# One-key attention: the front of each group placed eight steps earlier relative to its scores

**Trace summary.** One profiled execution on the slowest core, in us unless ns is written; L12 is line 12 of the kernel. 1 busy time (PEld: TensorE's weight loads), 2 busy tenths in 40 slices (PEclk: granted clock), 3 DMA queues, 4 the chain that ended last, 5 costly groups with the idle time before them and its releaser, 6 DMA issues. The chain is left out here.

```text
span 1593.1 us, 30935 instructions
## 1 busy us (share of the span) xinstructions
PE 1268.5 (80%) x11215; PEld 937.3 (59%) x11215; DVE 1050.3 (66%) x2055; ACT 770.6 (48%) x1433; POOL 512.0 (32%) x467
## 2 busy tenths in 40 slices
PE   4998677888763359999999828892788876899997
PEld 2665456676652349999999727742454442555664
DVE  5998669887645556666666475556676766577554
ACT  4777446666533324444444322034254546666743
POOL 2223159887852025555455301052011111000000
PEclk9999788888765569999999955556799999999999
DMA  7775285455407213222322180003443330342230
GB/s 268 247 244 205 90 143 111 94 106 85 65 2 309 116 54 94 91 90 91 105 93 77 44 326 13 2 1 64 121 78 64 68 48 2 106 134 69 73 127 27
DMA packets 100045, 165.09 MB, mean 104 GB/s; under 512 B 14902, under 2 KB 63802, under 8 KB 98620
## 3 DMA queue, kind: packets, MB, share of 16 engines
q1 hardware_dynamic: 90876, 138.20, 31.0%
q0 software_dynamic: 8640, 24.65, 4.9%
q10 hardware_dynamic: 384, 0.26, 0.1%
HBM read 110.61 MB, written 52.30 MB: 102 GB/s over the span
## 5 line engine op out<-in xcount | busy, mean ns | idle before, releaser
L1781 POOL TENSOR_TENSOR r_siml<-r_sim,r_simh 128x512 f16<-128x512 f32 x128 | 156.2, 1241 | 34.3 <-ACT r_simh L1692 33.7
L2684 DVE TENSOR_REDUCE q_mx<-q_pS 128x4 f32<-128x512 f32 x128 | 87.6, 686 | 63.3 <-PE q_pS L2570 62.8
L2967 ACT ACTIVATE q_ex<-q_pE 128x512 f32<-128x512 f32 x128 | 75.7, 598 | 104.6 <-PE q_pE L2591 104.6
L1087 POOL DMA_INDIRECT expert_results<-mt_yout,m_deliver x78 | 77.6, 995 | 149.3 <-ACT mt_yout L1175 137.3
L1692 ACT ACTIVATE r_simh<-r_sim 128x512 f16<-128x512 f32 x128 | 79.9, 627 | 88.4 <-DVE r_sim L1555 81.7
L1120 PE MATMUL mt_pU<-mt_xh,m_w 128*128 128x256 f16 x624 | 116.2, 274 | 1.5 <-DVE mt_xl L1205 1.5
L1120 PE MATMUL mt_pV<-mt_xh,m_w 128*128 128x256 f16 x624 | 115.6, 274 | 0.0
L1555 DVE TENSOR_TENSOR r_sim<-r_pS,r_causal 128x512 f32<-128x512 f32 x128 | 86.8, 682 | 36.5 <-PE r_pS L1467 36.1
L1079 POOL DMA_INDIRECT mt_xin<-token_rows,m_fetch x78 | 86.6, 1110 | 68.1 <-POOLq L778 44.7
L1131 PE MATMUL mt_pY<-m_w,mt_hh 128*128 x624 | 106.4, 273 | 1.0 <-DVE mt_hl L1219 1.0
L3245 PE MATMUL s_pY<-s_w,s_hh 128*128 128x256 f16 x576 | 99.9, 273 | 8.3 <-DVE s_hl L3465 6.9
(11 more groups left out here) (587 smaller groups left out, 3733.9 us busy)
## 6 DMA issues: line engine op xcount, KB each, us to landing
s_spread_share<-shares SPq DMA_DIRECT2D x32, 512.0 KB, 6.0
a_pf<-in_L_ffn_W SPq DMA_DIRECT2D x24, 512.0 KB, 6.4
m_w<-split_w SPq DMA_DIRECT2D x6, 2048.0 KB, 22.2
split_w<-a_ph SPq DMA_DIRECT2D x24, 256.0 KB, 3.8
split_w<-a_pl SPq DMA_DIRECT2D x24, 256.0 KB, 4.3
r_kstack<-k_bounce SPq DMA_DIRECT2D x48, 128.0 KB, 4.2
r_qstack<-q_bounce SPq DMA_DIRECT2D x48, 128.0 KB, 5.3
q_Q<-m_bounce SPq DMA_DIRECT2D x24, 256.0 KB, 6.7
```

What stands on the lines that cost most here:

```text
L1087: pool.indirect_dma_start(results[:, :], bass.IndirectOffsetOnAxis(ap=deliver[:, at:at + 1], axis=0), yout[n % 2][:, a, :], None).then_inc ...
L1781: pool.tensor_tensor(siml[n % RING][:, :], sim[n % SIMS][:, :], simh[n % RING][:, :], ALU.subtract)\
L2684: dve.tensor_reduce(mx[:, at:at + UNIT], pS[n % 2][:, :, :], AX, ALU.max).then_inc(s["taken"], 1)
L2967: act.activation(ex[n % RING][:, :], pE[n % 2][:, :], ACT.Exp, scale=ATT).then_inc(s["exp"], 1)
```

**Starting point.**

| what | us |
|---|---|
| time, median of 3 | 1594.52 (1591.56 to 1595.14) |
| the profiled execution's own time | 1594.87 |
| span of the profiled execution | 1593.1 |
| matrix engine (PE) busy | 1268.5 (80%) |
| vector engine (DVE) busy | 1050.3 (66%) |
| scalar engine (ACT) busy | 770.6 (48%) |
| first and last `measure` product start | 1116.7 and 1330.1 |
| first and last `score` product start | 1134.5 and 1345.7 |

**Computes.**

```python
def _L1_xattn_ref(q, k, v, Wq, bq, Wk, bk, Wv, bv):
    B, S, D = q.shape                       # 32, 128, 256
    qp = (q @ Wq + bq).reshape(B, 16, S, 16)
    kp, vp = k @ Wk + bk, v @ Wv + bv
    att = jnp.einsum('bhsd,btd->bhst', qp, kp) * (1.0 / math.sqrt(D))
    att = jax.nn.softmax(att, axis=-1)
    out = jnp.einsum('bhst,btd->bhsd', att, vp)
    return out.transpose(0, 2, 1, 3).reshape(B, S, D)
...
x = x + _L1_xattn_ref(_layernorm(x, axis=-1), ctx_1024, ctx_1024, ...)
```

**Change tried.** Every operation of the front is given by its distance in steps from its group's first score, through a new helper `due`, and every distance is 8 more than it was, from the statistics to the load of the stacked queries; the loads of the context keep their place. The list of steps begins one group earlier (-4 in place of -3).

```diff
-            for i in range(-3, NG):
+            for i in range(-4, NG):
                 for u in range(UNITS):
                     run(i, u)
+        def due(i, u, at):
+            g, rest = divmod(i * UNITS + u - at, UNITS)
+            return g if rest == 0 and 0 <= g < NG else None
...
-                    g = i + 2
-                    if 0 <= g < NG:
-                        if u == 4 and g + 1 < NG:
-                            load_context(g + 1)
-                        if u == 11:
-                            store_q(g)
-                        if u == 13:
-                            load_q(g)
+                    g = due(i, u, -44)
+                    if g is not None and g > 0:
+                        load_context(g)
+                    g = due(i, u, -29)
+                    if g is not None:
+                        store_q(g)
+                    g = due(i, u, -27)
+                    if g is not None:
+                        load_q(g)
...
-                        if u in (1, 2):
-                            turn_rows(g, u - 1)
-                        if u in (7, 8):
-                            project_q(g, u - 7)
-                        if u == 11:
-                            project_k(g)
-                        if u == 12:
-                            project_v(g)
+                    for a in range(DC):
+                        g = due(i, u, -39 + a)
+                        if g is not None:
+                            turn_rows(g, a)
+                        g = due(i, u, -33 + a)
+                        if g is not None:
+                            project_q(g, a)
+                    g = due(i, u, -29)
+                    if g is not None:
+                        project_k(g)
+                    g = due(i, u, -28)
+                    if g is not None:
+                        project_v(g)
...
-                        if u in (1, 2, 3, 6):
-                            rs.rows(dve, X, g, (1, 2, 3, 6).index(u))
-                        if u == 7:
-                            rs.combine(dve, g)
+                    for b, at in enumerate((-55, -54, -53, -50)):
+                        g = due(i, u, at)
+                        if g is not None:
+                            rs.rows(dve, X, g, b)
+                    g = due(i, u, -49)
+                    if g is not None:
+                        rs.combine(dve, g)
...
```

More of the change, by code:

```diff
@@ L2743, in step @@
                         finish(m)
-                    g = i + 3
-                    if 0 <= g < NG:
-                        if u in (1, 2, 3, 6):
-                            rs.rows(dve, X, g, (1, 2, 3, 6).index(u))
-                        if u == 7:
-                            rs.combine(dve, g)
[L2750 to L2760, removed]
@@ L2761, in step @@
-                    if (i, u) == (-2, 15):
-                        dve.memset(whole(Q[2]), 0.0).then_inc(cleared[2], 1)
[L2763 to L2770, removed]
+                    for b, at in enumerate((-55, -54, -53, -50)):
+                        g = due(i, u, at)
+                        if g is not None:
+                            rs.rows(dve, X, g, b)
@@ new lines, in step @@
+                    g = due(i, u, -49)
+                    if g is not None:
+                        rs.combine(dve, g)
+                    for b, at in enumerate((-45, -45, -42, -41)):
+                        g = due(i, u, at)
+                        if g is not None:
+                            norm(g, b)
+                    if i * UNITS + u == -41:
+                        split.low(dve)
+                        dve.wait_ge(s["bias_high"], 2)
+                        dve.scalar_tensor_tensor(rows[ONES:ONES + 1, :], bias[ONES:ONES + 1, :], SCALE,
+                                                 bias16[ONES:ONES + 1, :], ALU.mult, ALU.subtract)\
+                           .then_inc(s["bias_low"], 1)
@@ new lines, in step @@
+                    if i * UNITS + u == -25:
+                        dve.memset(whole(Q[2]), 0.0).then_inc(cleared[2], 1)
+                    for a in range(DC):
+                        g = due(i, u, -35 + a)
+                        if g is not None:
+                            low(g, a)
+                        g = due(i, u, -31 + a)
+                        if g is not None:
+                            q_low(g, a)
+                    g = due(i, u, -27)
+                    if g is not None:
+                        k_low(g)
@@ L2980, in step @@
                         keep(m)
[L2981 to L2992, removed]
+                    for a in range(DC):
+                        g = due(i, u, -37 + a)
+                        if g is not None:
+                            rows_high(g, a)
+                        g = due(i, u, -32 + a)
+                        if g is not None:
+                            q_high(g, a)
+                    g = due(i, u, -28)
+                    if g is not None:
+                        k_high(g)
+                    g = due(i, u, -27)
+                    if g is not None:
+                        take_v(g)
+                        if g == 0:
+                            clear(1)
                     if (i, u) == (NG - 2, 0):
@@ L3038, in step @@
                 def step(i, u):
-                    if 0 <= i + 3 < NG and u == 8:
-                        power_of_var(i + 3)
+                    g = due(i, u, -48)
+                    if g is not None:
+                        power_of_var(g)
                     if (i, u) == (NG - 2, 5):
```

**Estimate beforehand.** The matrix engine, issuing in order, was taken as the limit mid-stage. Waits 19.5, half clock 10.5 and idle start 5 made 35 us, less 6: 29 us, from 1594.5 to 1566 us, 8 in 10 between 1557 and 1580.

**After the run.** The edit saved 1.7% of the run time.

The kernel after takes 1564.89 us (median of 4, 1564.36 to 1567.04), the one before 1593.04 us (median of 4, 1591.38 to 1595.14). The ratio is 0.9825, 95% interval 0.9808 to 0.9843: 28 us less. The profiled execution after took 1564.36 us, its span is 1562.6 us.

The account below looks back on a forecast made before the run.

Parts of the forecast that it names:

- The main cause: Each group's first measuring product waits for the stacked queries: claimed to hold the matrix engine 19.5 us in seven waits.
- All seven waits go: At each first measuring product: some 13 us more load lead against 2 to 4 us waits, so 19.5 us saved.
- 1.5 us of half clock behind each wait: First few us after each of seven waits: matrix engine at half clock, 1.5 us lost each, 10.5 us saved.
- 5 us from the idle 7.45 us ahead of the first group: Before the first group: the second group's query projection fills the matrix engine's idle wait for the load, gaining 5 us.
- 6 us taken off for the end and for new waits: Deducted 6 us: early routing work binds the vector engine at the end, swallowing the last group's share; small waits surface.
- The other side: Moved loads queue beside the next stage's weight load, delaying maxima: 5 us a group, 1600 us; slower by over 0.2%: 0.02.

**Why the prediction was right.**

The forecast was 1566 us, within 1557 to 1580; measured were 1564.89. The direction and the main cause were right, and so was the size within its range. That the number came within 1.1 us was luck: the sum had 29 us of gain in this stage, which gained 24.5, and the rest of the measured 28 us lies outside the stage and is not explained. Two terms of the sum, the half clock and the work moved into the idle start, were too large.

**The main cause.** Before, each group's first measuring product waited for its stacked queries to come back from DRAM: seven waits of 2.1 to 4.1 us, 19.5 us in total, and behind most of them some us at half clock. After, there is none. That these waits are what the time was lost to is shown by the kernel before with a third of that load left out and nothing moved: it took 1569.28 us where the full one took 1595.44 in the same round, a gain of 24 to 26 us against the 28 of the change. The same third left out of the kernel after brought nothing (1566.49 us).

**All seven waits go.** Right. The trace after has no wait for the queries, and a middle group takes 23.7 us in place of 27.4.

**1.5 us of half clock behind each wait.** Right where it was read, in the middle groups: busy time 23.18 to 21.66 us with the granted clock from 0.94 to 1.00. The row that it was estimated from (0.96 over 25 us) ends 1.8 us behind a wait and so holds only the start of the half clock; over a whole group the clock was 0.94. Over the stage the term was mis-sized: 10.5 us were summed, and from the first turned rows to the last score the matrix engine's busy time fell from 195.1 to 187.8 us, 7.3 us. The first group alone gave 3.7 us (25.04 to 21.36, the clock from 0.82 to 0.96), and together with the second to fifth and the seventh 10.7. But the sixth had a clock of 1.00 already in spite of its wait of 3.12 us, the work that moved from it to the start of the stage cost 1.3 us more there, and the last fifteen steps lost 2.0 us, at a clock of 0.74 in place of 0.90 behind the same wait of 1.91 us for the exponentials.

**5 us from the idle 7.45 us ahead of the first group.** This step failed as it was put. The second group's query projection did move there, but it waited 4.80 us for the low half of its rows (`q_xl`) and then ran at half clock, so the first measuring product came 24.9 us after the first turned rows in place of 21.9, and the first score 43.1 in place of 39.8:

```profile
1101.19 2.05 PE L2531 MATMUL q_pP<-q_natural,q_xn 128*128 128x128 f32 x16 [1.69 <-DVE q_xn L2735]
1108.04 0.61 PE L2513 MATMUL q_pP<-q_ones,q_bias_rows 128*128 128x512 f16 x1 [4.80 <-DVE q_xl L2740]
...
1113.67 0.39 PE L2575 MATMUL q_pS<-q_KM,q_Q 128*128 128x128 f16 x4
```

The moved work paid where it was taken away: in the sixth group, which now lacks half of a front (174 matrix instructions in place of 197), 26.7 us became 20.7, 3.0 us less than a middle group after. The two, 3.3 us lost and 3.0 won, nearly balance, where the prediction had 5 us of gain.

**6 us taken off for the end and for new waits.** Right in kind, about right in size. The last fifteen steps took 1.8 us longer (17.7 to 19.5). From the first turned rows on, the matrix engine's idle time fell by 17.3 us (55.6 to 38.3) where the eight waits for the load, 26.9 us, had gone: 9.6 us of other idle surfaced, the wait for the vector engine's split rows (2.9 to 7.9 us) and for its maxima (3.2 to 8.2 us) above all. The 4.80 us ahead of the first group are among them. The seventh group, said to be bound by the vector engine, still gained 2.7 us.

**Summed on the trace.** Idle 17.3 and busy 7.3 us less make the 24.5 us (rounded) of the stage. The medians differ by 28 us, with an interval of 25 to 31. The start of the stage lay anywhere in 6 us over eight profiles, and 3.3 us apart in two profiles of the kernel before, so the remaining 3.6 us are not put down to the change, nor ruled out.

**The other side.** The strongest way to slower was that the moved loads, beside the next stage's weight load, hold up the placing of the maxima, the 4 KB copies that each group's scores need. The kernel after has no wait for them. The mechanism is real, but the placings come every eight steps, and a move by eight steps keeps the load's place between them. With the load issued just ahead of a placing and nothing else moved, the kernel took 1624.77 us, with waits of 5 to 10 us for the placed maxima in seven of the eight groups; with the front four steps early it took 1579.46 us, with 10.9 us of such waits.

**What the prediction did not see.** It put the end of the waits down to the load's earlier issue alone. With the whole front eight steps early but the queries' store and load back at their old place the kernel took 1576.44 us, so some 16 us (9 to 21 by the interval) came without an earlier load. There the middle waits were 0.8 to 1.5 us at full clock, most likely because the front work beside the load was now the two query projections (3.0 us) in place of the turning (2.0 us). That this exchange is the reason was read from the two timelines and not run by itself. Where the load hardly matters, with a third of it left out of both kernels, moving the front was worth only some 3 us (1569.28 to 1566.49), so the moved work pays mainly by what it covers.

**What to carry to other kernels.**

Where an engine issues in order and waits for a load each round, compare the time from the load's issue until it is all in (here 9.2 us) with the work that the engine has meanwhile (6.7 us). The 2.5 us between them, in seven rounds, and the 1.5 us that the half clock behind such a wait cost again made most of the 28 us. When a load is moved forward, look at what shares its queue: 4 KB that were needed soon, issued behind 768, cost 32 us here, and a shift by a whole period of the small transfers (eight steps) was safe where half a period was not. Before moving work, try the kernel with part of the suspected load's bytes left out: the time that this saves (here 24 to 26 us) tells about what moving it can bring (28).

**What the runs showed of the hardware.**

The length of a wait alone did not decide the clock. Middle groups with waits of 2.46 to 2.63 us ran at a granted clock of 0.94, those with 0.8 to 1.5 us at 1.00, but the sixth group before ran at 1.00 with a wait of 3.12 us inside it, and in a second profile of the same kernel at 0.94 with one of 2.69 us. And the same wait of 1.91 us near the end was followed by half clock until about 1338 us before, some 4 us, but until about 1311 us after, some 9 us. At half clock the products of a query projection start 0.43 us apart and at full clock 0.215, the levels 1.2 and 2.4 GHz. The Trainium skill, page "TensorE: Matmul & The Clock Gate", section "HAM oscillation — how this bites in real kernels", describes a kernel whose wait for a transfer in each round makes the next round start at half rate, so that the penalty is paid once a round. The trace before agrees, with 1.5 us more busy time in each middle group than after.

A transfer of 4 KB took a median of 1.8 us to land, and 6.7 us in the kernel that issued it behind 768 KB on the same queue.
